# Graph attention: values of two tiles in one block every fourth step, six slots of exponentials

## What was changed

The values of tiles 2i and 2i+1 are issued one behind the other in every fourth step, instead of one tile in every second step. E gets six slots instead of four, and the wait of the exponential counts by six.

```diff
+SLOTS_E = 6
...
-        E = sb("E", [128, 4, PIECE], F32)
+        E = sb("E", [128, SLOTS_E, PIECE], F32)
...
-                              E[0:P, (2 * i + h // 2) % 4, C * (h % 2):C * (h % 2) + C],
+                              E[0:P, (2 * i + h // 2) % SLOTS_E, C * (h % 2):C * (h % 2) + C],
...
                 v, w = unit_b(k, r - LAG - 5)
-                values = v is not None and w % 2 == 0
+                values = v is not None and w % 4 == 2
                 alone = not exists(k)
                 if exists(k) and r < UNITS:
                     scores_a(b, k, r)
                 if values and not alone:
+                    values_b(b, v, w // 2 - 1)
                     values_b(b, v, w // 2)
...
                 if values and alone:
+                    values_b(b, v, w // 2 - 1)
                     values_b(b, v, w // 2)
...
             def exp_b(b, k, u):
-                if u >= 4 or k >= 1:
-                    act.wait_ge(pv_done, upto(b, k, T, u // 2 - 1))
+                if u >= SLOTS_E or k >= 1:
+                    act.wait_ge(pv_done, upto(b, k, T, (u - SLOTS_E) // 2 + 1))
...
-                    nc.scalar.activation(E[0:P, u % 4, C * a:C * a + C], bank_b(k, u)[0:P, a, 0:C], ACT.Exp, scale=0.2
+                    nc.scalar.activation(E[0:P, u % SLOTS_E, C * a:C * a + C], bank_b(k, u)[0:P, a, 0:C], ACT.Exp, scale=0.2
```

## The program it belongs to

```python
scores = jnp.einsum('hbnd,hbdm->hbnm', f_self, f_other)
masked = a_h * scores
masked = jnp.where(masked >= 0, masked, 0.2 * masked)
masked = masked / jnp.sqrt(jnp.float32(ATT))
masked = masked + jnp.where(a_h == 0, jnp.float32(-1000000000.0), jnp.float32(0.0))
attn = jax.nn.softmax(masked, axis=-1)
...
node_features = jnp.einsum('bhnm,bhmo->bhno', attn, feats)
```

## Where the time went without the edit

| what | value |
|---|---|
| median of 3 runs | 7090.04 us (7088.83 to 7091.26) |
| the profiled execution: time, span | 7086.9 us, 7085.1 us |
| TensorE (PE) busy | 6514.0 us, 92% |
| VectorE (DVE) busy | 5931.2 us, 84% |
| ScalarE (ACT) busy | 2795.4 us, 39% |
| L540 values | 9216 matmul records, 1191.5 us busy |
| L716 maximum | 2499.5 us busy in pA |
| L743 relu and mask | 2641.1 us busy in pB |

### Profiler output for the unedited kernel

One profiled execution on the slowest core, in us unless ns is written; L12 is line 12 of the kernel. 1 busy time (PEld: TensorE's weight loads), 2 busy tenths in 40 slices (PEclk: granted clock), 3 DMA queues, 4 the chain that ended last, 5 costly groups with the idle time before them and its releaser, 6 DMA issues. The chain is left out here.

```text
span 7085.1 us, 97585 instructions
## 1 busy us (share of the span) xinstructions
PE 6514.0 (92%) x35958; PEld 2574.2 (36%) x35958; DVE 5931.2 (84%) x8885; ACT 2795.4 (39%) x5266; POOL 1861.4 (26%) x1783
## 2 busy tenths in 40 slices
PE   6999999999999999999999999999999999999999
PEld 2333443334433343333433334333343333433334
DVE  6999579995799948999489994899948999499991
ACT  1444414443144532445224452244513445134450
POOL 2333123330233302333023330233302332033320
PEclk9999999999999999999999999999999999999999
DMA  5433144332344323443234432434224342344420
GB/s 116 112 108 101 48 103 112 108 98 56 98 112 109 93 61 97 110 116 87 56 102 108 117 83 59 105 108 117 74 62 109 109 117 66 70 109 112 112 60 5
DMA packets 298713, 656.42 MB, mean 93 GB/s; under 512 B 114298, under 2 KB 151162, under 8 KB 298234
## 3 DMA queue, kind: packets, MB, share of 16 engines
q1 hardware_dynamic: 298234, 650.17, 35.6%
HBM read 625.43 MB, written 24.58 MB: 92 GB/s over the span
## 5 line engine op out<-in xcount | busy, mean ns | idle before, releaser
L996 ACT ACTIVATE E<-pB 125x500 f32<-125x500 f32 x4336 | 2304.7, 585 | 2433.8 <-PE pB L529 2433.7
L716 DVE CUSTOM_DVE_ANT_0 pA<-pA,M 125x1000 f32<-125x1000 f32 x2088 | 2499.5, 1197 | 256.1 <-PE pA L477 209.7
L743 DVE SCALAR_TENSOR_TENSOR pB<-pB,MT 125x1000 f32<-125x1000 f32 x2168 | 2641.1, 1219 | 71.3 <-PE pB L516 69.8
L516 PE MATMUL pB<-FS,FO 96*125 96x500 bf16 x4336 | 1572.3, 411 | 121.5 <-ACT E L996 10.6
L477 PE MATMUL pA<-FO,FS 96*125 96x500 bf16 x4176 | 1315.3, 397 | 291.2 <-DVE cm L716 257.0
L1118 POOL TENSOR_SCALAR M<-A 125x1000 bf16<-125x1000 f32 x576 | 590.2, 1025 | 3344.1 <-issue 1548.5
L529 PE MATMUL pB<-FQ,FO 98*125 98x500 bf16 x4336 | 1295.8, 380 | 12.3 <-DVE pB L743 12.2
L658 PE MATMUL pB<-AT,M3S 125*64 125x500 fp8e4 x10368 | 1186.1, 377 | 37.6 <-DVE M3S L889 37.5
L540 PE MATMUL pO<-E,VA 125*17 125x500 f32 x9216 | 1191.5, 589 | 3.9 <-ACT E L996 3.9
L516 PEld LDWEIGHTS pB<-FS,FO 96*125 96x125 bf16 x4336 | 511.3, 135 | 1557.8 <-ACT E L996 1405.1
L1128 POOL TENSOR_SCALAR MT<-AT 125x1000 bf16<-125x1000 f32 x576 | 590.3, 1025 | 1510.5 <-issue 1471.4
(11 more groups left out here) (88 smaller groups left out, 2428.5 us busy)
## 6 DMA issues: line engine op xcount, KB each, us to landing
A<-in_adj SPq DMA_DIRECT2D x576, 437.5 KB
AT<-in_adj_turned SPq DMA_DIRECT2D x576, 437.5 KB
A<-in_adj SPq DMA_DIRECT2D x576, 50.8 KB
AT<-in_adj_turned SPq DMA_DIRECT2D x576, 50.8 KB
scratch<-E SPq DMA_DIRECT2D x48, 375.0 KB, 2.8
FO<-scratch SPq DMA_DIRECT2D x48, 375.0 KB, 12.5
FS<-scratch SPq DMA_DIRECT2D x288, 62.5 KB, 3.3
E<-in_x SPq DMA_DIRECT2D x48, 125.0 KB
```

The source lines that it names most:

```text
L516: last = mm(bank_b(k, u)[0:P, a, 0:C], FO[0:KS, h, P * i:P * i + P], FS[:, slot(k, 3), h, :], start=True, stop=True)
L716: v.tensor_tensor_reduce(pu, pu, banks(M16[:, p % 3, :]), 1.0, NEG, ALU.add, ALU.max, cm[:, p // NJ % 2, h, p % NJ:p % NJ + 1]).then_inc(m ...
L743: v.scalar_tensor_tensor(out=pu, in0=pu, scalar=0.0, op0=ALU.max, in1=MT[:, e % RING, u // PAIRS % 2, :].unsqueeze(1).broadcast_to([P, 2, C]),
L996: nc.scalar.activation(E[0:P, u % 4, C * a:C * a + C], bank_b(k, u)[0:P, a, 0:C], ACT.Exp, scale=0.2).then_inc(exp_done, 1)
```

## On the chip

The kernel now needs 6.3% more time.

With the change the kernel takes 7536.25 us (median of 4 runs, 7524.27 to 7537.6) against 7089.43 us, a ratio of 1.0626 with a 95% interval of 1.0608 to 1.0645: 447 us slower, where 275 were predicted. It lies above the stated range, which ended at 7440 us.

The account below looks back on a forecast made before the run. VectorE was taken to set the pace where maximum and relu run side by side, TensorE being fuller in each graph's last chunk. The sum was 7090 + 288 - 13 = 7365 us, range 7260 to 7440.

Parts of the forecast that it names:

- VectorE has the pace, and the block lengthens the way from relu to relu: Steps with maximum and relu: VectorE busy 50.00 of 50 us; path between relus 0.83 to 0.97 us longer every fourth step.
- A stall of 0.94 us per block: Chunks with maxima alongside: 12 blocks stall about 11.3 us per chunk, net +7.2 us, +288 us over 8 graphs.
- small VectorE operations: Per chunk with maxima alongside: these were to cover 1.1 us of the 11.3 us of stall.
- the stalls before the change: Per chunk with maxima alongside: about 3.0 us of existing stall, 18 x 0.14 and 0.5 where turning the result falls.
- All matmuls keep their speed: Whole kernel: left unsaid; the prediction had the same matmuls run and gave no term for a clock change.
- joining saves up to 13 us: Last chunk of each graph, without maxima: TensorE fuller, 48.13 against 45.65; up to 0.14 us per joined block, 13 us total.
- Six slots release nothing: Exponential's slots: more release nothing, since values lie before the exponential needing the slot with either number; no time term.
- The strongest way to the other side: Everywhere, if TensorE's delays set the pace: halved blocks save 80 us, ending at 7010 us; chance of faster 0.08.

## Review

### Why the prediction was right in its direction and wrong in its size

The main cause of the 447 us is the joined block of values between two relus. VectorE sets the pace where both passes run side by side: in each step it does the maximum of one unit and the relu of another. TensorE has about as much time between the scores that feed the maximum (into pA, first kind) and those that feed relu (into pB, second kind) as one tile of values takes. One tile's block lasts 0.97 us and made VectorE wait for 0.14 us; the joined block lasts 1.80 us and makes it wait for 0.98 us. With the two tiles issued one each in neighbouring steps the kernel took 7149.44 us and not 7536.25. A chunk of 48 steps with both passes, in which the clock didn't fall, went from 113.1 to 121.5 us, the fifth of each graph from 109.7 to 117.3. Over five such chunks of 8 graphs that is 8 x (4 x 8.4 + 7.6) = 330 us. The clock, which fell in about one block of ten, cost another 89 us, and the last chunks of the 8 graphs together 24.

Point by point:

- **VectorE has the pace, and the block lengthens the way from relu to relu.** Right. The idle time ahead of relu rose from 71.3 to 534.0 us.
- **A stall of 0.94 us per block, 7.2 us per chunk, 288 us in all.** The mechanism was right, the size too low: 0.98 us, 8.4 us per chunk, 330 us, so 42 us too few. The prediction's own terms, a stall of 0.14 us made longer by at least 0.83, give 0.97 and not 0.94. Per chunk, three things made it too low and one made it too high: the 12 stalls were 0.5 us longer in all; small VectorE operations covered 0.3 us and not 1.1, since ten of the 12 block steps grew by the full 0.84 us and only two by less (0.81 and 0.59); the step ahead of each block grew by 0.03 us, 0.3 in all, which had no term; and, the other way, the stalls before the change were about 3.4 us (1.7 that the other values steps gave back, and 12 x 0.14) and not 3.0.
- **All matmuls keep their speed.** This was assumed without being said, so a fall of the clock was put at nothing, and it is the largest miss. TensorE now waits twice ahead of each block, 0.52 us at a time, and the granted clock fell to half 49 times in the chunks with both passes, where it had fallen twice. A block at half clock took 3.04 and not 1.87 us, and relu waited 2.17 and not 0.84 us. These chunks took 4502.9 us before and 4921.5 after, and 4921.5 - 4502.9 - 330 = 89 us. Matmuls added in the free time before the blocks brought the falls to 5 and the time to 7462.66 us, 74 us less. That is still above the range, which ended at 7440 us, so the clock alone doesn't account for the miss.
- **In the last chunk of a graph, where the second pass runs alone, joining saves up to 13 us, since TensorE is the fuller engine.** Wrong in sign: it cost 24 us (590.0 to 614.1). TensorE was 48.13 of 50 us busy there, but the busy share said nothing of the order: the exponent matmuls and the next scores wait behind 1.87 us of values, ScalarE waits 1.73 us for them (0.93 behind one tile before), and VectorE waits in turn. The length of one block isn't all of it: with the two tiles issued one each in neighbouring steps this phase cost 17 us as well (607.3), so most of the loss comes already when the values of two tiles lie close together. This rests on the traces; no kernel changed that phase alone. It wasn't slower in the kernel with six slots and the values issued as before (590.8 us).
- **Six slots release nothing.** Right: with the slots alone the kernel took 7094.3 us, ratio 1.0 (0.9991 to 1.0009).
- **The strongest way to the other side, fewer starts of blocks saving 0.14 us each.** The saving exists on TensorE (1.80 us for two tiles, twice 0.97 before) but lies where VectorE doesn't wait for it.

The terms add up: 330 + 89 + 24 + 5 (convolutions and the rest, not explained) = 448 us, the difference of the two spans. The 89 us are what is left of these chunks beside the 330, and the kernel with the added matmuls gave 79 of them back for 44 of the 49 falls. The gap to the 275 us predicted is 42 + 89 + 37 + 5 = 173 us.

The Trainium skill (TensorE: Matmul & The Clock Gate, HAM oscillation) describes a kernel whose TensorE waits for DMA in every turn of its loop, so that each next burst starts at the low clock. What is seen here is like it in that work after waits meets the low clock, and differs in the waits: here they were for VectorE, of about half a microsecond each, between matmuls, and the falls were in about one block of ten (49 falls, 480 blocks).

### What to carry to other kernels

Where two engines alternate in a fixed order, measure how much of a third job fits between the two hand-overs; where a job just fits, joining it with another adds nearly the whole length of the second to every such step, here 0.84 of 0.97 us, though the total work is the same or less. Joining work also empties the steps that it is taken from: look at what the clock does there, and count matmuls on the critical path at both speeds before trusting a sum made at one. A busy share near 100% doesn't say that an engine gains from fewer switches; look at who waits behind the longest piece of its queue.

### What the runs showed of the hardware

- Waits of TensorE of only 0.52 us, twice in a row among matmuls, were followed in about one case of ten by a fall of the granted clock to 0.50, and doubling other matmuls around those waits took 44 of 49 falls away: more TensorE work, 74 us less time. Each fall cost about 1.8 us, since it met the block that VectorE was waiting for.
- Eight matmul records of values (four heads in four column groups, 17 columns each) took 0.97 us until the next full-width scores, and sixteen took 1.80 us: the second tile added 0.83 us, so joining saved TensorE 0.14 us per block.
